# A graph network on one core: VectorE's order in the attention stage, and 15 picked columns in the first relational layer

## The chip, the cores and the metric

The kernel runs on one core of a Trainium2 chip. The metric is the device time of one execution in microseconds (us), given as the median of several executions. The engines are called PE (TensorE: matrix products and transposes), DVE (VectorE), ACT (ScalarE), POOL (GpSimd, which here issues the indirect DMAs that gather rows) and SP (SyncE, which issues the other DMAs). PSUM is the memory into which TensorE writes; it has eight banks of 512 float32 numbers per partition.

## The reference

A graph of 3125 nodes with 16 features each and 103125 directed edges, sorted by target node, goes through four residual blocks, each followed by a layer norm: two graph convolutions, four rounds of an edge-conditioned message passing, two relational convolutions, and one attention layer. The two that the change touches are, in short:

```python
def _rgcn_layer(x, src, dst, edge_type, W, root, bias):      # 16 -> 32, then 32 -> 16 features
    out = x @ root + bias
    for r in range(8):
        mask = (edge_type == r)
        s = segment_sum(x[src] * mask[:, None], dst)
        out = out + (s / clip(segment_sum(mask, dst), 1.0)[:, None]) @ W[r]
    return out

def attention(feat, efeat, W_msg, b_msg, W_attn, b_attn, src, dst):
    w_m = (efeat @ W_msg + b_msg).reshape(E, 16, 16)         # one 16 x 16 matrix per edge
    w_a = (efeat @ W_attn + b_attn).reshape(E, 16, 16)
    e1, e2 = w_m * feat[src][:, :, None], w_a * feat[src][:, :, None]
    ex = exp(e2 - segment_max(e2, dst)[dst])
    attn = ex / segment_sum(ex, dst)[dst]
    return segment_sum(e1 * attn, dst).sum(axis=1)
```

## The kernel before

**Tiling.** The sorted edges lie on 128 partitions with 806 columns, so that a column holds 128 edges and a node's edges follow each other along a partition. The message stages work through 31 chunks of 26 columns, the attention stage through 62 chunks of 13 columns (J3). The loops are written out for the first and last chunks and run in a Fori loop between (over_chunks with two chunks a turn, over_chunks3 with three). Every engine has its own program, and the order of each is written out by hand: an instruction waits for a semaphore's count (wait_ge) and raises another one when it is done (then_inc). Buffers come in pairs or rings, and the same counts say when they are free.

**First relational layer (rgcn1).** A chunk needs 26 rows per partition, one for each edge's source node. Fourteen columns are gathered by POOL from a table in DRAM that holds each node's row for each relation (L735, one indirect DMA a column). The other twelve are picked by TensorE: make_hot (L1582, VectorE) builds rows of ones and zeros, and for each column 15 bf16 matmuls (L1101, 5 blocks of nodes by 3 parts of a float32 number) bring five candidate rows of 16 features. The columns come in two groups of six. VectorE's keep() takes the right candidate: a product with a mask (L1639), a reduction (L1646), and a product that spreads the 16 features over the 8 relations (L1656, by_rel). Then TensorE's by_relation turns three columns at a time (L1226, four blocks, banks 2 and 3), ScalarE copies a block to by_relT (L958), and TensorE multiplies it with the eight relations' matrices (L1236, RW1k, banks 6 and 7); two blocks are turned, then both are multiplied, then the other two. After that TensorE makes the picks of the next chunk. VectorE multiplies the gathered columns by the edges' weights (L1754), then the picked ones out of PSUM (L1758), and sums along the edges of a node with a scan (L1769) and two copies (L1771, L1778). The second relational layer (rgcn2) does the like with nine picked columns. The layers' root products (x @ root) are made by TensorE in bank 4 (rgcn1) before the layer's chunks begin, and added from PSUM (add_dense) when the last chunk is done.

**Attention.** For each column one fp32 product (L1301, scores3) of the edge features with a 17-row weight matrix gives 512 numbers per edge, the scores e2 before their feature (256) and the messages (256), in a ring of six banks. VectorE's score (L1887) multiplies them with the source node's features (POOL's gather of 16 floats a row, L771) into vals. The segment maximum is formed in two runs along the 13 columns: rise (L1898) carries the maximum upward from column to column, beginning with the last column of the chunk before, and level (L1923) carries it downward from column 12. TensorE then makes scores minus maxima (L1314, L1315, diffs3: a product with the unit matrix and one with its negative, into banks 6 and 7, one column first and then six pairs), ScalarE exponentiates them back into vals (L986). When all are there, weigh (L1946) multiplies the messages by the exponentials, and the sums run upward over the columns (add_up, L1932). What comes over from the chunk before is scaled by an exponential (carry, L1952) and added to column 0 (L1956); that exponential (decay, L991) is of the difference of the two chunks' maxima (fall, L1940, on VectorE into drop).

The order on VectorE is that of attend(k), which works on chunk k and chunk k + 1: 13 scores of chunk k + 1, each followed by the upward maximum of the column before; weigh, carry scale and carry add of chunk k; 12 sums of chunk k alternating with 12 downward maxima of chunk k + 1; the peak difference of chunk k + 1. TensorE's body3(k) makes six score columns of k + 1, the seven differences of k, and the other seven score columns.

## Time and profile before

| | |
|---|---|
| median of 3 executions | 7766.22 us (7764.2 to 7766.62) |
| the profiled execution | 7763.14 us |
| its span in the trace | 7761.3 us |
| busy in the span: TensorE | 6323.3 us (81%) |
| VectorE | 6123.4 us (79%) |
| GpSimd | 5364.6 us (69%) |
| ScalarE | 2987.7 us (38%) |
| first relational layer, period of a chunk | about 20 us, 31 chunks |
| attention stage, period of a chunk | about 31.5 us, 62 chunks |

The span runs from the first to the last instruction of the trace, and the profiled time has 1.8 us more around it. Busy time is an average over stages with different limits, so each stage is read by itself below. Times in the rows are us from the span's start; the granted clock (PEclk) is TensorE's, as a share of 2.4 GHz, so that 0.50 is 1.2 GHz. The first relational layer lies at about 4290 to 4900 us, the attention stage at about 5725 to 7670 us.

### The profile page before, as it was taken

How to read it: one execution, taken by the hardware profiler on the slowest of the kernel's cores; microseconds unless marked ns; L12 is line 12 of the kernel's file. 1: busy time of each engine (PE TensorE's matmuls, PEld its weight loads, DVE VectorE, ACT ScalarE, POOL GpSimd, SP SyncE). 2: the span in 40 equal slices, each digit the busy share in tenths (PEclk: the TensorE clock that was granted, in tenths of full speed). 3: DMA queues.
4: the chain of work that ended last, by engine and by line, in shares of the span. 5: the costliest groups of instructions: out<-in, count | busy, mean ns of one | idle time of the engine just before them, and what ended most of it. 6: DMA issues, size and time to landing. Idle time of an engine off the chain costs nothing.

```text
span 7761.3 us, 159575 instructions
## 1 busy us (share of the span) xinstructions
PE 6323.3 (81%) x57231; PEld 4630.8 (60%) x57231; DVE 6123.4 (79%) x10291; ACT 2987.7 (38%) x4196; POOL 5364.6 (69%) x5031
## 2 busy tenths in 40 slices
PE   0999799799799979988997888667768888888883
PEld 0666799677677767776776877666633333333331
DVE  8444588699799969996997666455569999999998
ACT  1565000688688868877884000000001111111112
POOL 1777577667577757767774777677767777777773
PEclk9999799799899989998998666677779999899996
DMA  4554222333333323333333222211124444444444
GB/s 148 144 157 154 47 69 67 87 115 119 91 106 121 112 82 121 112 100 103 114 114 88 54 50 54 40 31 29 27 74 165 165 174 174 173 167 165 165 166 162
DMA packets 357647, 854.91 MB, mean 110 GB/s; under 512 B 170693, under 2 KB 273067, under 8 KB 320487
## 3 DMA queue, kind: packets, MB, share of 16 engines
q1 hardware_dynamic: 201463, 737.15, 26.6%
q0 software_dynamic: 151552, 62.66, 6.8%
q10 hardware_dynamic: 4464, 52.82, 1.6%
q8 instruction: 109, 1.79, 0.1%
q14 instruction: 59, 0.48, 0.0%
HBM read 396.10 MB, written 456.18 MB: 110 GB/s over the span
## 4 chain that ended last, share of the span: by engine, by line
DVE 30%; issue 26%; POOL 20%; PE 15%; ACT 6%; DMA 2%; DVEq 1%; SPq 0%; ACTq 0%; POOLq 0%
POOL arena L735 17%; PE ps L1101 8%; DVE arena L1898 5%; DVE arena L1932 5%; PE ps L1150 4%; DVE arena L1727 3%; ACT ps L914 3%; DVE arena L1946 3%; DVE arena L1734 3%; POOL arena L748 2%; ACT arena L836 2%; DVE arena L1923 2%; DVE arena L1639 2%; DVE arena L1769 2%; PE ps L1048 1%
## 5 line engine op out<-in xcount | busy, mean ns | idle before, releaser
L735 POOL DMA_INDIRECT arena<-table,index x2635 | 2581.2, 980 | 941.5 <-issue 750.5
L1101 PE MATMUL ps<-arena 128*128 128x80 bf16 (+1 forms) x42780 | 2225.8, 216 | 118.1 <-DVE arena L1582 81.0
L1101 PEld LDWEIGHTS ps<-arena 128*128 128x128 bf16 x42780 | 2139.2, 103 | 289.0 <-issue 94.7
L1150 PE MATMUL ps<-kW3s,arena 128*128 128x256 f32 x6448 | 1669.3, 395 | 150.5 <-ACT ps L914 145.5
L771 POOL DMA_INDIRECT arena<-table,index x806 | 1424.3, 1767 | 273.6 <-issue 239.0
L1150 PEld LDWEIGHTS ps<-kW3s,arena 128*128 128x128 f32 x6448 | 1140.9, 190 | 416.2 <-ACT ps L914 264.7
L735 POOL DMA_INDIRECT arena<-rel,index x961 | 1012.3, 1053 | 351.0 <-issue 279.8
L1727 DVE TENSOR_TENSOR arena<-ps,arena 128x512 f32<-128x512 f32 x1612 | 1084.5, 679 | 86.9 <-PE ps L1150 86.9
L1301 PE MATMUL ps<-arena 128*128 128x512 f32 x1612 | 856.2, 689 | 323.9 <-DVE arena L1887 281.2
L1734 DVE TENSOR_REDUCE arena<-arena 128x32 f32<-128x512 f32 x1612 | 1077.5, 675 | 0.0
L836 ACT ACTIVATE arena<-arena,neg_lanes 128x1408 bf16<-128x1408 f16 x496 | 722.7, 1459 | 649.0 <-DMA arena<-pick_index 535.2
L914 ACT ACTIVATE ps<-bias_rows 128x512 f32<-128x512 f32 x1364 | 789.4, 584 | 397.5 <-DVE arena L1727 369.6
L986 ACT ACTIVATE arena<-ps 128x256 f32<-128x256 f32 x434 | 245.9, 566 | 1685.3 <-PE ps L1315 1685.3
L1301 PEld LDWEIGHTS ps<-arena 128*128 128x128 f32 x1612 | 348.4, 222 | 821.0 <-issue 424.7
L843 ACT ACTIVATE arena<-arena 128x1408 bf16<-128x1408 bf16 x496 | 674.4, 1361 | 0.0
L1639 DVE TENSOR_TENSOR arena<-ps,pick_mask 128x480 f32<-128x480 f32 (+1 forms) x620 | 377.4, 635 | 360.5 <-PE ps L1101 342.9
L1887 DVE TENSOR_TENSOR arena<-ps,arena 128x512 f32<-128x512 f32 x806 | 546.1, 684 | 16.6 <-PE ps L1301 9.8
L1932 DVE SCALAR_TENSOR_TENSOR arena<-arena 128x512 f32<-128x512 f32 x744 | 552.3, 742 | 2.6
L1314 PE MATMUL ps<-arena,ident 128*128 128x256 f32 x868 | 448.9, 599 | 54.0 <-DVE arena L1923 16.4
L1315 PE MATMUL ps<-arena,neg_ident 128*128 128x256 f32 x868 | 418.3, 563 | 0.0
L1582 DVE TENSOR_SCALAR arena<-arena,lanes 128x1536 bf16<-128x1536 f16 (+2 forms) x620 | 364.2, 652 | 52.0 <-DMA arena<-pick_index 52.0
L1898 DVE SCALAR_TENSOR_TENSOR arena<-arena 128x256 f32<-128x256 f32 x806 | 383.8, 476 | 6.5
(309 smaller groups left out, 5695.6 us busy)
## 6 DMA issues: line engine op xcount, KB each, us to landing
arena<-h_dram SPq DMA_DIRECT2D x124, 1664.0 KB
sum_rows<-arena SPq DMA_DIRECT2D x62, 3328.0 KB, 11.2
peak_rows<-arena SPq DMA_DIRECT2D x62, 1664.0 KB, 12.9
arena<-table,index POOLq DMA_INDIRECT x3441, 5.7
h_dram<-arena ACTq DMA_DIRECT2D x31, 1664.0 KB
arena<-pick_index SPq DMA_DIRECT2D x124, 352.0 KB
sums<-arena SPq DMA_DIRECT2D x186, 208.0 KB
sums<-arena SPq DMA_DIRECT2D x62, 416.0 KB
```

The source lines that it names most:

```text
L735: nc.gpsimd.indirect_dma_start(r[:, u * C:(u + 1) * C], None, tables[st], bass.IndirectOffsetOnAxis(index[:, s, u:u + 1], 0))\
L771: nc.gpsimd.indirect_dma_start(xrows[s][:, u * 16:(u + 1) * 16], None, table16, bass.IndirectOffsetOnAxis(index3[:, s, u:u + 1], 0)).then_ ...
L836: nc.scalar.activation(far_off[near % 2][:, 0:m * P], pick_in[s][:, 0:m * P], ACT.Abs, bias=neg_lanes[:, near:near + 1]).then_inc(off_made, 1)
L843: nc.scalar.activation(hot[s][:, near - 1, 0:m * P], far_off[(near - 1) % 2][:, 0:m * P], ACT.Relu, bias=1.0, scale=-1.0).then_inc(hot_mad ...
L914: nc.scalar.activation(ps[:, W_BANKS[ring(W_RING, s, i)], :], bias_rows[:, :, :].rearrange("p a b -> p (a b)"), ACT.Copy).then_inc(bias_in, 1)
L1101: mm = nc.tensor.matmul(to, hot[s][:, near, c * P:(c + 1) * P], part[:, near, :], start=(near == 0 and q == 0), stop=(near == NEAR - 1 and ...
L1150: m = nc.tensor.matmul(ps[:, b, j * CC:(j + 1) * CC], h2s[s][:, (2 * i + j) * P:(2 * i + j + 1) * P], kW3s[:, :], start=False, stop=(j == ...
L1301: nc.tensor.matmul(ps[:, u % RING, :], efTs[s][:, u * P:(u + 1) * P], Wcat.rearrange("p a b -> p (a b)"), start=True, stop=True).then_inc( ...
L1727: v.tensor_tensor(prod[i % 3].rearrange("p t (o i) -> p t o i", o=16), ps[:, W_BANKS[ring(W_RING, s, i)], :].rearrange("p (t o i) -> p t o ...
L1734: v.tensor_reduce(sin3[:, :, 2 * i - 1:2 * i + 1].rearrange("p o t -> p t o"), prod[(i - 1) % 3].rearrange("p t (o i) -> p t o i", o=16), ...
L1898: v.scalar_tensor_tensor(out=peak[s][:, u, :], in0=before, scalar=flag3[s][:, 1, u:u + 1], in1=vals[s][:, u, 0:CC], op0=ALU.add, op1=ALU.m ...
L1932: v.scalar_tensor_tensor(out=vals[s][:, u, :], in0=vals[s][:, u - 1, :], scalar=flag3[s][:, 0, u:u + 1], in1=vals[s][:, u, :], op0=ALU.mul ...
```

## The change

**First relational layer.** It picks 15 columns in three groups of five instead of 12 in two of six, so 11 columns are gathered and TensorE makes 225 pick matmuls a chunk. A third bank is needed for the picks: bank 4, in which the root product lay until the end of the layer. So ScalarE copies the root product to SBUF (root_rows) ahead of the chunks, TensorE waits for that copy (root_out), and VectorE adds it from there (add_root, in both relational layers). by_relation now works in five blocks of three columns; each block is turned before the block ahead of it is multiplied, and the two slots of by_relT and of the transposes' banks alternate over chunks too, since five is odd. The spread of three columns that lie in two groups waits for the later group. The larger buffers are laid out anew.

**Attention.** The table of node rows for the gather holds each row twice (32 floats instead of 16, VectorE's tensor_copy into feat), POOL gathers 32 floats a column, and score takes two columns in one instruction (seven calls, the last for one column); `scored` counts calls, and FREED says which call freed a bank of the ring. The peak difference is made by TensorE, as two more matmuls after diffs3 into bank 7, and the decay's exponential reads PSUM and adds the boundary flag as its bias. VectorE's order in attend(k) changes: three score calls and two upward maxima of chunk k + 1, weigh of k, carry scale and carry add of k each between two upward maxima of k + 1, four more score calls with one upward maximum behind each, four sums of k alternating with the last four upward maxima of k + 1, eight sums with eight downward maxima, and four downward maxima by themselves.

The core of the diff (renamed counts, buffer layout and rgcn2's constants left out):

```diff
-PICK["rgcn1"] = (12, 2)
+PICK["rgcn1"] = (15, 3)
+TURN = 3
+BLOCKS1, BLOCKS2 = RP // TURN, PICK["rgcn2"][0] // TURN
...
+            banks = {"plain": range(groups), "mlp": (2, 3), "weighted": [b for b in (0, 1, 2, 4) if b != 2 or C32[st]]}[STAGES[st][2]]
...
-                    nc.gpsimd.indirect_dma_start(xrows[s][:, u * 16:(u + 1) * 16], None, table16,
+                    nc.gpsimd.indirect_dma_start(xrows[s][:, u * 32:(u + 1) * 32], None, table32,
...
+                act.wait_ge(dense_done, d + 1)
+                _, width, bank = DENSE[d][1][0]
+                for t0, num, piece in dense_all(bank, width):
+                    nc.scalar.activation(root_rows[:, t0 * width:(t0 + num) * width].rearrange("p (t c) -> p t c", c=width), piece,
+                                         ACT.Copy).then_inc(root_out, 1)
...
-                nc.scalar.activation(decay, drop, ACT.Exp).then_inc(decay_exp, 1)
+                nc.scalar.activation(decay, ps[:, 7, 0:CC], ACT.Exp, bias=flag3[s][:, 1, 0:1]).then_inc(decay_exp, 1)
...
                     pe.wait_ge(y_taken, base + -(-NT // per))
+                    pe.wait_ge(root_out, roots_out(d))
...
-                        for b in range(4):
-                            pe.wait_ge(spread, k * 2 + (b // 2 + 1))
-                            if not known(k) or k * 4 + b >= 2:
-                                pe.wait_ge(turned_out, k * 4 + (b - 1))
-                            for j in range(RP // 4):
-                                mm = nc.tensor.transpose(ps[:, 2 + b % 2, j * P:(j + 1) * P], by_rel[s][:, RP // 4 * b + j, :], ident[:, :])
-                            mm.then_inc(turned, 1)
-                            if b % 2 == 0:
-                                continue
-                            for c in (b - 1, b):
-                                pe.wait_ge(turned_out, k * 4 + (c + 1))
+                        for b in range(BLOCKS1 + 1):
+                            if b < BLOCKS1:
+                                at_ = (s + b) % 2
+                                pe.wait_ge(spread, k * 3 + ((TURN * b + TURN - 1) // 5 + 1))
+                                if not known(k) or k * BLOCKS1 + b >= 2:
+                                    pe.wait_ge(turned_out, k * BLOCKS1 + (b - 1))
+                                for j in range(TURN):
+                                    mm = nc.tensor.transpose(ps[:, 2 + at_, j * P:(j + 1) * P], by_rel[s][:, TURN * b + j, :], ident[:, :])
+                                mm.then_inc(turned, 1)
+                            if b:
+                                at_ = (s + b - 1) % 2
+                                pe.wait_ge(turned_out, k * BLOCKS1 + b)
...
+            FREED = [g - 2 if g >= RING // 2 else (0 if g == 0 else g - RING // 2) for g in range(TWOS)]
+
             def scores3(k, s, us):
                 for u in us:
-                    back_ = RING if u >= RING else (1 if u == 0 else J3 - RING)
-                    if not known(k) or k * J3 + u - back_ >= 0:
-                        pe.wait_ge(scored, k * J3 + (u - back_ + 1))
+                    if u % 2 == 0 and (u >= RING or not known(k) or k):
+                        pe.wait_ge(scored, k * TWOS + FREED[u // 2])
...
+                    if g == 1 and (not known(k) or k >= 1):
+                        pe.wait_ge(decay_exp, k)
...
+                pe.wait_ge(risen_exp, k * TWOS + (TWOS - 1))
+                nc.tensor.matmul(ps[:, 7, 0:CC], ident[:, :], peak[(s - 1) % R3][:, J3 - 1, :], start=True, stop=False)
+                nc.tensor.matmul(ps[:, 7, 0:CC], neg_ident[:, :], peak[s][:, 0, :], start=False, stop=True).then_inc(dropped, 1)
...
+            def add_root(d, y, width):
+                dve.wait_ge(root_out, roots_out(d))
+                step(v.tensor_tensor(y, y, root_rows[:, 0:NT * width].rearrange("p (t c) -> p t c", c=width), ALU.add))
...
-                add_dense(7, a, 4, 32)
+                add_root(7, a, 32)
...
-            v.memset(stat[:, 2, :], 0.0).then_inc(table_ready, 1)
+            v.tensor_copy(feat[:, :, 0:32].rearrange("p t (a c) -> p t a c", a=2),
+                          X[:, :, :].unsqueeze(2).broadcast_to([NP, NT, 2, 16])).then_inc(table_ready, 1)
...
-            def score(k, s, u):
+            def score(k, s, g):
+                u, n = 2 * g, min(2, J3 - 2 * g)
+                dve.wait_ge(wa_ready, k * J3 + (u + n))
+                v.tensor_tensor(vals[s][:, u:u + n, :].rearrange("p u (b o) -> p (u b) o", o=16),
+                                ps[:, u % 6:u % 6 + n, :].rearrange("p u (b o) -> p (u b) o", o=16),
+                                xrows[s][:, u * 32:(u + n) * 32].unsqueeze(2).broadcast_to([P, n * 32, 16]),
                                 ALU.mult).then_inc(scored, 1)
...
-            def fall(k, s):
-                dve.wait_ge(leveled, k * UP + UP)
-                v.scalar_tensor_tensor(out=drop, in0=peak[(s - 1) % R3][:, UP, :], scalar=flag3[s][:, 1, 0:1],
-                                       in1=peak[s][:, 0, :], op0=ALU.add, op1=ALU.subtract).then_inc(dropped, 1)
...
             def attend(k, s):
...
+                added = iter(range(1, J3))
                 if more:
-                    scores_and_peaks(k + 1, s1)
+                    ready_for_scores(k + 1, s1)
+                    score(k + 1, s1, 0)
+                    score(k + 1, s1, 1)
+                    rise(k + 1, s1, 0)
+                    score(k + 1, s1, 2)
+                    rise(k + 1, s1, 1)
                 weigh(k, s)
-                for u in range(1, J3):
+                if more:
+                    rise(k + 1, s1, 2)
+                scale_carry(k, s)
+                if more:
+                    rise(k + 1, s1, 3)
+                add_carry(k, s)
+                if more:
+                    rise(k + 1, s1, 4)
+                    for g in range(3, TWOS):
+                        score(k + 1, s1, g)
+                        rise(k + 1, s1, g + 2)
+                    for u in range(TWOS + 2, J3):
+                        add_up(k, s, next(added))
+                        rise(k + 1, s1, u)
+                for n, u in enumerate(added):
                     add_up(k, s, u)
                     if more:
-                        level(k + 1, s1, UP - u)
+                        level(k + 1, s1, UP - 1 - n)
                 if more:
-                    fall(k + 1, s1)
+                    for u in range(UP - 1 - (UP - (TWOS - 3)), -1, -1):
+                        level(k + 1, s1, u)
```

## Rows read from the trace of the kernel before

**Rows 1.** Busy time by stretch: from:to, length, PE, PEld, DVE, ACT, POOL, PEclk, DMA, GB/s.

```profile
4290.00:4895.00 605.00, 496.80 (x6503) 471.35 (x6503) 372.53 (x504) 59.08 (x122) 476.51 (x444) 0.69 0.21 52
5750.00:7643.00 1893.00, 1567.23 (x3240) 631.41 (x3238) 1870.18 (x3241) 262.91 (x539) 1407.89 (x822) 0.91 0.45 169
```

**Rows 2.** Timeline of VectorE, one attention period: start, duration, engine, line, operation, [idle before].

```profile
6506.73 1.06 DVE L1898 SCALAR_TENSOR_TENSOR arena<-arena 128x256 f32<-128x256 f32 x2
6507.71 3.62 DVE L1946 TENSOR_TENSOR arena<-arena 128x3328 f32<-128x3328 f32 x1
6511.25 0.68 DVE L1952 TENSOR_TENSOR arena<-arena 128x512 f32<-128x512 f32 x1
...
6512.77 0.75 DVE L1932 SCALAR_TENSOR_TENSOR arena<-arena 128x512 f32<-128x512 f32 x1
6513.44 0.48 DVE L1923 SCALAR_TENSOR_TENSOR arena<-arena 128x256 f32<-128x256 f32 x1
6513.84 0.75 DVE L1932 SCALAR_TENSOR_TENSOR arena<-arena 128x512 f32<-128x512 f32 x1
...
6525.60 0.49 DVE L1940 SCALAR_TENSOR_TENSOR arena<-arena 128x256 f32<-128x256 f32 x1
6526.04 1.29 DVE L1887 TENSOR_TENSOR arena<-ps,arena 128x512 f32<-128x512 f32 x2
...
6539.16 3.62 DVE L1946 TENSOR_TENSOR arena<-arena 128x3328 f32<-128x3328 f32 x1
```

**Rows 3.** Timeline of VectorE at the start of the attention stage.

```profile
5726.35 6.98 DVE L1923 SCALAR_TENSOR_TENSOR arena<-arena 128x256 f32<-128x256 f32 x12
```

**Rows 4.** Timeline of VectorE in the first relational layer, two weighted copies.

```profile
4615.56 1.04 DVE L1754 TENSOR_TENSOR arena<-arena,weight 128x448 f32<-128x448 f32 x1 [8.02 <-DMA arena<-rel,index]
...
4635.63 1.13 DVE L1754 TENSOR_TENSOR arena<-arena,weight 128x448 f32<-128x448 f32 x1 [6.68 <-DMA arena<-rel,index]
```

**Rows 5.** Timeline of TensorE and VectorE, from picks to transposes of one chunk.

```profile
4352.57 9.20 PE L1101 MATMUL ps<-arena 128*128 128x80 bf16 x180
...
4362.00 0.66 DVE L1639 TENSOR_TENSOR arena<-ps,pick_mask 128x480 f32<-128x480 f32 x1 [2.55 <-PE ps L1101]
4362.57 0.64 DVE L1646 TENSOR_REDUCE arena<-arena 128x96 f32<-128x480 f32 x1
4363.48 0.96 DVE L1656 TENSOR_TENSOR arena<-arena 128x768 f32<-128x768 f32 x1 [0.26 <-DVE arena L1646]
4364.57 1.19 PE L1226 MATMUL ps<-ident,arena 128*128 128x128 f32 x6 [2.81 <-DVE arena L1656]
```

**Rows 6.** Timeline of TensorE in a later chunk; then busy time by stretch.

```profile
4602.54 1.54 PE L1226 MATMUL ps<-ident,arena 128*128 128x128 f32 x6 [4.12 <-DVE arena L1656]
...
4604.18 2.77 PE L1236 MATMUL ps<-RW1k,arena 128*128 128x32 f32 x12
...
4610.80 8.17 PE L1101 MATMUL ps<-arena 128*128 128x80 bf16 x180
...
4614.82 3.36 PE L1101 MATMUL ps<-arena 128*128 128x80 bf16 x89
...
4605.00:4606.00 1.00, 1.00 (x7) 1.00 (x6) 1.00 (x3) 0.00 (x0) 0.80 (x1) 0.50 0.10 16
4616.00:4617.00 1.00, 1.00 (x33) 1.00 (x30) 1.00 (x2) 0.00 (x0) 0.69 (x2) 1.00 0.14 19
```

**Rows 7.** Timeline of TensorE's score matmuls in the attention stage, six columns each.

```profile
5725.49 5.39 PE L1301 MATMUL ps<-arena 128*128 128x512 f32 x12 [2.36 <-DVE arena L1887]
...
6506.87 7.93 PE L1301 MATMUL ps<-arena 128*128 128x512 f32 x12 [4.83 <-DVE arena L1887]
...
6538.31 7.57 PE L1301 MATMUL ps<-arena 128*128 128x512 f32 x12 [4.63 <-DVE arena L1887]
...
6569.73 7.12 PE L1301 MATMUL ps<-arena 128*128 128x512 f32 x12 [4.62 <-DVE arena L1887]
```

**Rows 8.** Timeline of ScalarE in the attention stage, a period's last exponential.

```profile
6527.71 0.60 ACT L986 ACTIVATE arena<-ps 128x512 f32<-128x512 f32 x1 [1.52 <-PE ps L1315]
```

More of the change, by code:

```diff
@@ L315, in build @@
         LAST = (N3 - 1) % R3
-        xrows = [carve(P, J3 * 16) for _ in range(R3)]
+        xrows = [carve(P, J3 * 32) for _ in range(R3)]
         efTs = [carve(P, J3 * P) for _ in range(R3)]
@@ L320, in build @@
         flag3 = [carve(P, 2, J3) for _ in range(R3)]
-        drop = carve(P, CC); decay = carve(P, CC)
+        decay = carve(P, CC)
         carry = carve(P, 2, CC)
@@ L436, in dense_all, with roots_out @@
                 yield t0, n, ps[0:NP, bank + t0 // per, 0:n * width].rearrange("p (t c) -> p t c", c=width)
+        def roots_out(d):
+            return sum(len(list(dense_all(bank, width))) for i in range(7, d + 1) for _, width, bank in DENSE[i][1])
         block = ctx.enter_context(nc.Block())
@@ L446, in gather_base @@
             return [16 * cols * (HALF + 1), 16 * cols * HALF]
+        C32 = [PICK_C.get(name, C) == 32 for name, C, _ in STAGES]
         def pick_groups(st):
@@ L451, in pick_groups @@
             per = -(-m // groups)
-            return [(g, CH - m + g * per, min(per, m - g * per), (2 if STAGES[st][2] == "mlp" else 0) + g) for g in range(groups)]
+            banks = {"plain": range(groups), "mlp": (2, 3), "weighted": [b for b in (0, 1, 2, 4) if b != 2 or C32[st]]}[STAGES[st][2]]
+            return [(g, CH - m + g * per, min(per, m - g * per), banks[g]) for g in range(groups)]
         def hots_of(st):
@@ L760, in gather3 @@
                 if not known(k) or k >= R3:
-                    pool.wait_ge(scored, k * J3 - (R3 - 1) * J3)
+                    pool.wait_ge(scored, k * TWOS - (R3 - 1) * TWOS)
                 if not known(k):
@@ L1331, in _ @@
             pe.wait_ge(sums_made, N3 * (J3 - 1))
-            pe.wait_ge(scored, N3 * J3)
+            pe.wait_ge(scored, N3 * TWOS)
             pe.wait_ge(peaked, N3 * J3)
@@ L1894, in rise @@
                 before = peak[s][:, u - 1, :] if u else peak[(s - 1) % R3][:, UP, :]
-                dve.wait_ge(scored, k * J3 + (u + 1))
+                if u % 2 == 0:
+                    dve.wait_ge(scored, k * TWOS + (u // 2 + 1))
                 if u or not known(k) or k:
@@ L1908, in scores_and_peaks @@
                     dve.wait_ge(rows_stored[s], third_of(k) * 32)
-                for u in range(J3):
-                    for j, (u0, u1) in enumerate(FIRST_X):
-                        if first and u == u0:
-                            dve.wait_ge(x_first[j], 16 * (u1 - u0))
-                    score(k, s, u)
-                    if u:
-                        rise(k, s, u - 1)
-                rise(k, s, UP)
             def level(k, s, u):
```

112 lines of the change are left out of this document (59 added, 53 removed).

## The prediction

> **What bounds the kernel now.** I read four views, in this order: the busy times by stretch, VectorE's instructions in order of time in the attention stage, TensorE's and ScalarE's in the same place, and all engines in single column chunks of the first relational layer. All durations are of the profiled execution (span 7761.3 us, 7763.1 us with what lies around it), 3.1 us under the median of 7766.2.
>
> The attention stage is VectorE's: it works 1870 of 1893 us, TensorE 1567 [rows 1]. One period of its loop is 31.45 us, from one weighing product (L1946) to the next [rows 2]. Starts, not durations, count there, since an instruction begins before the one in front has ended when it needs nothing from it: a downward maximum in alternation takes 0.40 us of the period, a sum 0.67, a score 0.61 or a little less [rows 2]. An instruction that needs its predecessor's result starts later: twelve downward maxima in a row took 6.98 us, 0.58 each [rows 3]. The difference, 0.19, is what alternation is worth, once per dependent pair. The period is then 13 scores 7.8, 13 maxima upward 5.3, the weighing 3.54, carry scale and carry add 1.52, 12 sums and 12 downward maxima 12.8, the peak difference (L1940) 0.44.
>
> In the first relational layer no engine is near full: in 605 us TensorE is busy 497, VectorE 373, GpSimd 477, at a mean granted clock of 0.69 [rows 1]. Two things set its period of 20.07 us (first weighted copy to first weighted copy [rows 4]), nearly at the same length. One is GpSimd's 14 gathers per chunk: VectorE waits 8.0 and 6.7 us for them. The other is a ring between TensorE and VectorE: picks of the next chunk, mask, reduction, spread by relation (L1656), transposes (L1226), products (L1236), picks again. In one chunk the picks took 9.2 us, and the transposes began 2.8 us after their end [rows 5]; from the first transposes to the next picks it is 8.26 us, and those picks took 8.17 [rows 6]. The ring alone is 19.2 to 20.3 us long. Cutting gathers frees only the first of the two.
>
> **Attention, VectorE's share.** Six pairs of score calls become single calls. From two sizes of the same operation, 3328 elements in 3.54 us and 512 in 0.61 [rows 2], an element costs 1.04 ns and a start 0.07, so a merged pair saves 0.07, six 0.41 us. (Bounds: nothing, and 0.14 a pair if a start from PSUM is twice that.) The peak difference leaves VectorE: 0.44, and 0.11 by which it waited for the maximum in front. The last two upward maxima no longer wait on each other: 0.19. Carry scale and carry add get a maximum between them and each neighbour: 1.52 becomes 1.2, 0.32. Against it: only eight downward maxima still find a sum to alternate with, since four sums go beside upward maxima 9 to 12; the last four run in a row, 4 x 0.19 = 0.77. Net 0.41 + 0.55 + 0.19 + 0.32 - 0.77 = 0.70 us per period; 60 periods: 42 us.
>
> The Trainium skill, VectorE: DVE Perf Modes, section "The TRN2 errata — SBUF-src ops pay a fixed extra latency per instruction", puts the start of an operation that reads PSUM at 120 cycles against 58 from SBUF; at the page's 0.96 GHz six merges would save 0.75 us a period, by estimate 20 us more over the stage than my 0.41. The rows speak against it: a whole 512-element score takes 0.61 us, less than 512 + 120 of those cycles [rows 2].
>
> **Attention, the new wait.** The weighing of chunk k used to come 13.6 us after the last downward maximum of k; now three score calls and two maxima stand between, 3 x 1.14 + 2 x 0.40 = 4.2 us. It waits for the last exponential, and everything later on VectorE is queued behind it. Count from the end of a chunk's last score call. VectorE: one maximum and four pairs of sum and maximum, 4.6; eight pairs of 1.06, 13.1; four maxima in a row, 15.4; then 4.2: the weighing is wanted at 19.6. TensorE first owes six score columns of the next chunk, 12 matmuls in 5.2 us at the high clock [rows 7], until 5.3; then the first difference, 0.86, and six of 4 x 0.43 = 1.72 (pitch from the same 12), each not before its maxima. VectorE holds the fourth wide one to 13.2; the last two, whose maxima now come at double pace, follow at TensorE's own pace and end at 18.6; the exponential takes 0.60 [rows 8]: ready at 19.3. The slack is 0.3 us. At the low clock it goes: once the six columns end after 7.4 instead of 5.3, TensorE stays behind to the end. Before, those 12 matmuls took 7.93, 7.57 and 7.12 us in three successive periods, behind idle times of 4.6 to 4.8 us [rows 7]; the excess over 5.39 is half of the time spent at the low clock. In the new order TensorE is idle, by the same count, 2.2 us before the thirteenth column (it waits for the fourth score call) and 2.9 after it, so I expect the same clock. Those three lengths give stalls of 0.5, 0.1 and 0: mean 0.2, 60 x 0.2 = 13 us. Bounds: none, and 1 us a period.
>
> The two difference matmuls for the decay (0.86 us) and their exponential fall beside VectorE's weighing, 3.5 us before the carry needs them; uncovered they would cost 1.5 a period. Gathering 32 floats a row leaves the number of gathers; GpSimd works 1408 of 1893 us there [rows 1], so even a tenth more stays hidden. At the ends of the stage the first weighing comes 7 us sooner with that much less scored behind it, the last waits 9 longer: +2. The table copy of 800 elements stands where a small fill stood: under +1, from the 768-element product of 0.96 [rows 5]. **Attention: -42 + 13 + 3 = -26 us.**
>
> **First relational layer.** GpSimd falls to 11/14 of its gathers, about 15.8 us a chunk. The ring gets longer. From the end of the picks: the third group's mask 0.23 later, 0.48 to the next start, reduction 0.56, wait 0.27, spread 0.82, transposes 0.13 later: 2.5 us (five columns, scaled from the six of [rows 5]; the first three transposes fit in before). Four more blocks of transposes, 12 x 0.214 = 2.6, and 30 product matmuls, 30 x 0.214 = 6.4; that pitch from 12 in 2.77 us at a granted clock of 0.50 [rows 6]. Their copies by ScalarE are hidden, because a block is now copied while TensorE works on its neighbour; before, two such waits stood in the 8.26. Picks: 45 more. Late in the picks the granted clock is 1.00 and the pitch (3.36 - 0.2)/88 = 0.036 [rows 6], so the 45 take 1.6, on 8.17 for the 180: 9.8 (9.3 to 10.8 for other chunks). Sum 21.3. The high clock lasts past the picks into the transposes (six took 1.19 in one chunk, 1.54 in another [rows 5, 6]); longer picks push that further: -0.5, giving 20.8. VectorE's other work (hot rows of 1920 elements, weighted copies, scan) lies beside TensorE's products and picks, which end later. So +0.75 x 30 = 22 us. Ahead of the first picks TensorE now waits for ScalarE's copy of the root product, two pieces of up to 0.6 like [rows 8]: 1.2, and 45 picks more 1.6: +3; the last chunk ends without a late gather: -2. In the second layer the like wait lies beside gathers: 0. The larger relation table and its copies by ScalarE in the preamble lie off the path: 0 (1 us uncovered). **Layer: +23 us**, bounds 0 and +45 (by the picks' 9.3 to 10.8 and 0 to 1 us of high clock in the transposes).
>
> **Sum.** 7766.2 - 26 + 23 = 7763 us.
>
> **Rivals.**
> Slower: TensorE becomes the attention stage's bound by way of the exponentials. Place: the weighing's wait. Point: six score columns ending later than 7.4 us. For it: a slack of 0.3, and three lengths that lie at the edge or beyond. Against: waits of TensorE further on absorb most of the excess. At 1 us a period 60 - 13 = +47: 7810 us. The same sign has the two-column call saving nothing (the change does not do what it says): +25, 7788.
> Faster, moderate: the wait never shows (-13), or the ring stays at about 20.1 because the clock is up for more of the transposes (-22), or both: 7728 to 7750 us. The page's dearer PSUM start would give 7743; as a mechanism of the score calls it has 0.03 of this case's chance.
> Faster, large: the less broken ring keeps the clock high through transposes and products, and GpSimd sets 15.8 us: (20.8 - 15.8) x 30 = 150 less, 7613 us. Against it: TensorE was busy without a gap in the products, and the granted clock was 0.50 all the same [rows 6].
>
> **How the numbers follow.** 0.2% of this kernel, 15.5 us, is about what a measurement can tell from no change. Gain and loss nearly cancel: forecast 7763, from 7751 to 7782, chance 0.44. Slower, by the late exponentials or an idle merge, 7782 to 7810: 0.24. Faster, moderate: 0.28; large: 0.04. Range 7728 to 7797: it takes in the moderate rival and the lower half of the slower one.
>
> **What would show it.** Right: attention periods of 30.7 to 31.3 us, the weighing waiting 0 to 0.5 us for ScalarE's exponential; relational periods of 20.4 to 21.2 us, no VectorE wait for gathers, TensorE idle about 2 us between its first and second block of transposes. Wrong: two-column scores at 1.2 us; waits over 0.5 us before the weighing; relational periods under 20 us.

## The result, and the profile after

The changed kernel takes 7665.55 us (median of 4 executions, 7664.19 to 7671.36) against 7766.1 before: a ratio of 0.9872, interval 0.9855 to 0.9889, some 100 us less. The forecast was 7763 us, with a range of 7728 to 7797: the time lies 62 us below the range.

The traces say where the 98.9 us of span went. The first relational layer, from its first scan to its last, fell from 603.4 to 545.4 us (4296.06 to 4899.45 before, 4296.94 to 4842.38 after): 58 us, where 23 us more were forecast. Everything from the second relational layer's last scan to the end of the span, the attention stage that is, fell from 2107.5 to 2065.9: 42 us, where 26 were forecast. What lies between moved by less than 1 us.

Busy time by stretch of the changed kernel, with the columns of [rows 1]; the stretches are the two stages, then a time of products in two chunks:

```profile
4290.00:4840.00 550.00, 496.44 (x8138) 487.36 (x8138) 424.65 (x600) 75.67 (x154) 375.10 (x352) 0.81 0.22 58
5689.00:7565.00 1876.00, 1573.86 (x3529) 708.98 (x3528) 1852.87 (x2862) 278.18 (x549) 1596.13 (x827) 0.89 0.47 175
...
4598.00:4601.00 3.00, 3.00 (x32) 3.00 (x30) 2.86 (x6) 1.48 (x3) 2.24 (x2) 1.00 0.07 11
4562.00:4566.00 4.00, 4.00 (x22) 4.00 (x23) 2.17 (x4) 0.91 (x2) 3.23 (x5) 0.50 0.09 12
```

TensorE's busy time in the relational layer is the same to 0.4 us (496.44 against 496.80), with a quarter more instructions (8138 against 6503): the granted clock rose from 0.69 to 0.81. In some chunks the transposes and products now run at the full clock, in others at half, as before [rows 6].

TensorE's timeline of those two chunks, from the second block's transposes to the next picks:

```profile
4558.19 0.55 PE L1245 MATMUL ps<-ident,arena 128*128 128x128 f32 x3 [1.68 <-DVE arena L1685]
4558.57 0.82 PE L1254 MATMUL ps<-RW1k,arena 128*128 128x32 f32 x6
...
4563.50 2.61 PE L1254 MATMUL ps<-RW1k,arena 128*128 128x32 f32 x12
4565.92 9.82 PE L1118 MATMUL ps<-arena 128*128 128x80 bf16 x225
...
4597.71 0.55 PE L1245 MATMUL ps<-ident,arena 128*128 128x128 f32 x3 [1.86 <-DVE arena L1685]
4598.09 0.75 PE L1254 MATMUL ps<-RW1k,arena 128*128 128x32 f32 x6
...
4600.94 1.60 PE L1254 MATMUL ps<-RW1k,arena 128*128 128x32 f32 x12
4602.38 0.81 PE L1118 MATMUL ps<-arena 128*128 128x80 bf16 x18
```

The same work takes 7.7 us in the first (4558.19 to 4565.92) and 4.7 us in the second (4597.71 to 4602.38). Ahead of both TensorE stands for 1.7 to 1.9 us, waiting for the second of VectorE's three spreads (L1685); before, it stood 2.8 to 4.1 us there, for the first of two [rows 5, 6]. Which clock a chunk gets does not follow from its own standing: the longer one, 1.86 us, lies ahead of the fast chunk.

VectorE's waits from 4400 to 4800 us tell the second difference. First a line of the kernel before (engine, line waited for: total us, times, longest):

```profile
DVE arena L1754 <- DMA arena<-rel,index: 136.1, 20, 8.0
```

and of the changed kernel:

```profile
POOL pace L742 <- DVE arena L1783: 42.3, 14, 3.8
DVE arena L1668 <- PE ps L1118: 41.9, 42, 2.2
PE ps L1245 <- DVE arena L1685: 39.5, 22, 1.9
DVE arena L1787 <- PE ps L1254: 27.2, 16, 2.1
```

The wait for gathers [rows 4] is gone. GpSimd now waits for VectorE, and VectorE and TensorE wait for each other: the ring alone sets the period, as forecast, but it is 18.2 us long and not 20.8.

In the attention stage, VectorE and then ScalarE and TensorE of one period, to be held against [rows 2, 7, 8]:

```profile
6512.87 2.59 DVE L1947 SCALAR_TENSOR_TENSOR arena<-arena 128x256 f32<-128x256 f32 x5
6515.81 2.36 DVE L1918 TENSOR_TENSOR arena<-ps,arena 128x1024 f32<-128x1024 f32 x2 [0.35 <-issue]
...
6520.06 3.61 DVE L1962 TENSOR_TENSOR arena<-arena 128x3328 f32<-128x3328 f32 x1
6523.60 0.47 DVE L1930 SCALAR_TENSOR_TENSOR arena<-arena 128x256 f32<-128x256 f32 x1
6523.99 0.68 DVE L1971 TENSOR_TENSOR arena<-arena 128x512 f32<-128x512 f32 x1
6524.59 0.47 DVE L1930 SCALAR_TENSOR_TENSOR arena<-arena 128x256 f32<-128x256 f32 x1
...
6519.10 0.60 ACT L1002 ACTIVATE arena<-ps 128x512 f32<-128x512 f32 x1 [1.12 <-PE ps L1336]
...
6500.31 7.59 PE L1320 MATMUL ps<-arena 128*128 128x512 f32 x12 [2.92 <-DVE arena L1918]
```

The last exponential ends at 6519.70 and the weighing (L1962) begins at 6520.06: a slack of 0.36 us, where 0.3 was counted, although TensorE's six score columns took 7.59 us. But this period follows on the loop's turn, and the 0.35 us for which VectorE stands there (at 6515.81) is that slack. In the next period the weighing begins as soon as the exponential has ended:

```profile
6550.60 3.62 DVE L1962 TENSOR_TENSOR arena<-arena 128x3328 f32<-128x3328 f32 x1
...
6549.96 0.60 ACT L1002 ACTIVATE arena<-ps 128x512 f32<-128x512 f32 x1 [1.12 <-PE ps L1336]
```

So it is in two of three periods of the loop: the slack is used up, and the weighing hardly waits, 0.05 us in the mean of the loop.

### The profile page after: what moved, and what is told of

Same layout as the page of the kernel before. It is cut to its first block, busy times and chain, and to the rows that moved or that the text cites. A ratio compares the mean times of both kernels' runs of the same rounds, so it can differ in the third digit from the quotient of the medians.

```text
span 7662.4 us, 162908 instructions
## 1 busy us (share of the span) xinstructions
PE 6314.6 (82%) x59153; PEld 4718.8 (62%) x59153; DVE 6127.7 (80%) x9949; ACT 3019.9 (39%) x4230; POOL 5459.5 (71%) x4938
## 4 chain that ended last, share of the span: by engine, by line
issue 25%; PE 24%; DVE 22%; POOL 18%; ACT 6%; DMA 2%; DVEq 1%; SPq 0%; ACTq 0%; POOLq 0%
POOL arena L745 15%; PE ps L1118 7%; PE ps L1167 4%; DVE arena L1756 3%; PE ps L1320 3%; ACT ps L924 3%; DVE arena L1930 3%; DVE arena L1763 3%; POOL arena L758 2%; PE ps L1335 2%; PE ps L1336 2%; PE ps L1254 2%; ACT arena L846 2%; DVE arena L1668 2%; DVE arena L1798 2%
## 5 line engine op out<-in xcount | busy, mean ns | idle before, releaser
L745 POOL DMA_INDIRECT arena<-table,index x2635 | 2595.9, 985 | 940.4 <-issue 749.2
L1118 PE MATMUL ps<-arena 128*128 128x80 bf16 (+1 forms) x44175 | 2262.3, 215 | 120.1 <-DVE arena L1611 81.1
L1118 PEld LDWEIGHTS ps<-arena 128*128 128x128 bf16 x44175 | 2174.8, 102 | 291.4 <-issue 97.5
L781 POOL DMA_INDIRECT arena<-table,index x806 | 1611.1, 1999 | 251.9 <-issue 228.7
L1756 DVE TENSOR_TENSOR arena<-ps,arena 128x512 f32<-128x512 f32 x1612 | 1086.6, 680 | 86.8 <-PE ps L1167 86.8
L745 POOL DMA_INDIRECT arena<-rel,index x868 | 910.5, 1049 | 328.8 <-issue 255.1
L1918 DVE TENSOR_TENSOR arena<-ps,arena 128x1024 f32<-128x1024 f32 x434 | 490.6, 1142 | 17.2 <-PE ps L1320 9.2
L1335 PE MATMUL ps<-arena,ident 128*128 128x256 f32 x868 | 418.9, 564 | 7.6 <-DVE arena L1930 7.5
L1611 DVE TENSOR_SCALAR arena<-arena,lanes 128x1920 bf16<-128x1920 f16 (+2 forms) x620 | 371.4, 664 | 56.2 <-DMA arena<-pick_index 56.1
```

The lines of the kernel that those rows point to most:

```text
L745: nc.gpsimd.indirect_dma_start(r[:, u * C:(u + 1) * C], None, tables[st], bass.IndirectOffsetOnAxis(index[:, s, u:u + 1], 0))\
L781: nc.gpsimd.indirect_dma_start(xrows[s][:, u * 32:(u + 1) * 32], None, table32, bass.IndirectOffsetOnAxis(index3[:, s, u:u + 1], 0)).then_ ...
L1118: mm = nc.tensor.matmul(to, hot[s][:, near, c * P:(c + 1) * P], part[:, near, :], start=(near == 0 and q == 0), stop=(near == NEAR - 1 and ...
L1335: nc.tensor.matmul(to, ident[:, :], vals[s][:, u0:u0 + n, 0:CC], start=True, stop=False)
L1756: v.tensor_tensor(prod[i % 3].rearrange("p t (o i) -> p t o i", o=16), ps[:, W_BANKS[ring(W_RING, s, i)], :].rearrange("p (t o i) -> p t o ...
```

## The experiments

The clock and the relational period of all kernels, in one table. The period is the mean distance between the starts of the layer's 31 scans; the clock is the mean granted from 4400 to 4760 us. e2 and e5 leave out three gathers a chunk and so are no versions of the kernel; the fillers compute nothing that is used. The times of before, e1, after and e7 are medians of four executions or more, those of the others are of a single one; the kernel before took 7755 to 7767 us beside them.

| kernel | columns picked | blocks | gathers | TensorE's filler | period us | clock | time us |
|---|---|---|---|---|---|---|---|
| before | 12 | in pairs | 14 | | 20.1 | 0.68 | 7766.1 |
| e1 | 12 | in pairs | 14 | | 19.9 | 0.68 | 7716.1 |
| e2 | 12 | in pairs | 11 | | 18.4 | 0.72 | 7673.21 |
| e3 | 12 | one ahead | 14 | | 20.1 | 0.69 | 7717.74 |
| e5 | 12 | one ahead | 11 | | 18.2 | 0.74 | 7669.31 |
| e4 | 15 | in pairs | 11 | | 20.5 | 0.76 | 7734.49 |
| e6 | 15 | one ahead | 14 | | 19.8 | 0.78 | 7706.5 |
| after | 15 | one ahead | 11 | | 18.2 | 0.80 | 7665.55 |
| e7 | 15 | one ahead | 11 | 40, where it stands | 15.8 | 1.00 | 7595.0 |
| e13 | 15 | one ahead | 11 | 16, where it stands | 16.0 | 0.95 | 7593.26 |
| e14 | 15 | one ahead | 11 | 40, on the path | 19.9 | 0.82 | 7711.94 |

### e1, the attention change alone

```diff
-PICK["rgcn1"] = (15, 3)
+PICK["rgcn1"] = (12, 2)
```

with by_relation in pairs of blocks, as in the kernel before (the edits for that are left out here).

> The attention change alone: in the first relational layer 12 picked columns in two groups, transposes and products in pairs of blocks and 14 gathers a chunk, as before; the root copy and all of the new attention stage stay. If the two parts add up, as the stages in the changed kernel's trace say (attention 42 us less, relational layer 57 us less), this takes about 7724 us and the relational period is 20.1 us. If the new relational layer helped the attention stage (or the root copy costs), it is off that by over 5 us.

7716.1 us, against 7762.49 of the kernel before beside it: ratio 0.9944, interval 0.9927 to 0.996. The attention part alone is worth 46 us. In the traces the stage from the last scan of the second relational layer on takes 2063.9 us in e1 (5648.52 to 7712.4) and 2065.9 in the changed kernel: the new relational layer does nothing for it, and the two parts can be read apart. The time is 8 us under the expectation; 5 of them lie in the relational layer, which from its first scan to its last takes 598.4 us here and 603.4 before.

### e2 to e6, what shortened the relational period

e2, beside e1 (the counts that are waited for follow, and are left out here):

```diff
+GATHERS = {"rgcn1": 11}
...
-                        for u in range(u0, u1):
+                        us = range(u0, u1)
+                        if name in GATHERS:
+                            us = (list(us) + [19, 20, 21])[:GATHERS[name]]
+                        for u in us:
```

> As e1, but three of the 14 gathers of a chunk in the first relational layer are left out (the rows of three columns stay those of earlier work). Three theories of why the relational period fell to 18.2 us. Gathers: VectorE stood at its wait for gathers with the next chunk's mask, reduction and spread queued behind it, so TensorE stood too and its granted clock fell; here the wait goes, so the period falls by 1.5 us or more, to 18.6 or less, and the stage's granted clock rises from 0.69 to 0.75 or more. Pairs: what counts is that blocks are turned ahead of the products; here they are not, so the ring of 19 to 20 us stays, clock about 0.70. Picks: only the longer run of 225 picks holds the clock up; here there are 180, so 19 to 20 us and about 0.70.

e3, beside e1: by_relation with each block turned ahead of the products of the block before, as in the changed kernel, for four blocks.

> As e1, but with the blocks turned one ahead of the products (four blocks). 14 gathers set at least 19.9 us, so all theories expect a period of 19.9 to 20.2 us. The pairs theory expects a stage clock of 0.75 or more; the gathers and the picks theory about 0.70.

e4, beside the changed kernel: by_relation in pairs of blocks for five blocks.

> The changed kernel with its five blocks worked in the old order (turn two, multiply both, turn two, multiply both, turn and multiply the last). Gathers theory: within 0.7 us of 18.2, since only two or three waits for a copy come back. Pairs theory: 20 us or more, clock about 0.70. Picks theory: within 0.7 us of 18.2, clock about 0.80.

e5 is e3 with three gathers fewer, e6 the changed kernel with three gathers more, into columns that nobody reads.

> As e2 (12 picked columns, three of 14 gathers left out), but with the blocks turned one ahead of the products. With 15 columns this order was worth 2.3 to 2.6 us a period (20.5 in pairs, 18.2 piped); of that about 0.6 is the lone fifth block's uncovered copy, which 12 columns do not have, and the rest the clock. If the order lifts the clock by leaving TensorE no gap between blocks, the period falls from 18.4 to 17.3 or less and the clock rises from 0.73 to 0.78 or more. If it is the lone block alone that counts, 18.0 to 18.5 us and 0.73.

> The changed kernel with three gathers a chunk that nobody needs (14 instead of 11). If GpSimd's gathers set the period of the kernel before, this has it again: 19.9 to 20.2 us instead of 18.2, and the clock falls by itself to about 0.75, because TensorE waits. If the longer picks and the order gave the gain, it stays near 18.2.

No single theory stands. 14 gathers set 19.8 to 20.1 us whatever TensorE does (before, e1, e3, e6). Without three of them the old kernel's ring is not the 19.2 to 20.3 us that I had counted, but 18.4 (e2), at a clock of 0.72 where the gathers theory asked for 0.75. Its chunks take 17.7 and 19.9 us by turns: the long ones are as counted, in the short ones the clock is up for a part of the transposes and products. The kernel before has such chunks too. I had put the ring together from the slow parts of others, one of which [rows 6] also stood for gathers, with the next chunk's mask queued behind. This one of the kernel before takes 17.5 us from picks to picks:

```profile
4372.47 7.89 PE L1101 MATMUL ps<-arena 128*128 128x80 bf16 x180
4383.16 0.87 PE L1226 MATMUL ps<-ident,arena 128*128 128x128 f32 x6 [2.81 <-DVE arena L1656]
...
4390.01 2.25 PE L1101 MATMUL ps<-arena 128*128 128x80 bf16 x31
```

With 15 columns in pairs the period is 20.5 us, in most chunks 20.8, which is the forecast to the tenth, though partly by chance, since e4 has a wait that the count did not have. Turning one ahead is worth 2.3 us with five blocks and 0.2 with four (e5 against e2, as the theory of the lone fifth block has it). e4's timeline shows why there is a difference at all:

```profile
4559.97 0.55 PE L1245 MATMUL ps<-ident,arena 128*128 128x128 f32 x3 [1.85 <-DVE arena L1687]
...
4566.38 0.88 PE L1245 MATMUL ps<-ident,arena 128*128 128x128 f32 x3
4567.85 1.49 PE L1256 MATMUL ps<-RW1k,arena 128*128 128x32 f32 x6 [0.58 <-ACT arena L974]
```

The fifth block has no partner, and TensorE stands a second time, 0.58 us, for its copy. Some chunks of e4 have the full clock from the second block's transposes to the next picks, as the fast chunk of the changed kernel above:

```profile
4479.87 0.55 PE L1245 MATMUL ps<-ident,arena 128*128 128x128 f32 x3 [1.85 <-DVE arena L1687]
...
4485.95 1.28 PE L1118 MATMUL ps<-arena 128*128 128x80 bf16 x18
```

That is 6.1 us, against 4.7 (4597.71 to 4602.38). So 1.4 of the 2.3 us are the order itself, at the same clock; the rest goes with the clock, 0.76 against 0.80.

### e7, e13, e14: TensorE's standing and its clock

e7, in by_relation after the first block's transposes (e13: 16 instead of 40):

```diff
+                            if b == 0:
+                                p0, p1 = (a.rearrange("p a b -> p (a b)") for a in table_p[0:2])
+                                for j in range(40):
+                                    nc.tensor.matmul(ps[:, 5, 0:80], p0[:, 0:P], p1[:, 0:80], start=True, stop=True)
```

e14: the same 40 matmuls behind the last product, ahead of the next chunk's picks.

> The changed kernel with 40 bf16 matmuls of 80 columns (1.4 us at the high clock, 2.7 at the low one) that nobody reads, after the first block's transposes, where TensorE stands for about 2 us for VectorE's spread. If that standing lets the clock fall, the clock stays up, the stage's mean is 0.90 or more and the period 17.3 us: 26 us less than the changed kernel. If the clock falls for the float32 transposes and products themselves, it is 0.81 as before and the period 18.2 to 18.9, since at the low clock the filler is longer than the gap.

> As e7 with 16 filler matmuls instead of 40 (0.6 us at the high clock), so that TensorE still stands for about 1.5 us where the changed kernel has it stand 2.1. If any standing of that order lets the clock fall, the period stays near 18.2 us and the clock near 0.81; if the clock follows the length of the standing, it is between: 0.85 to 0.95 and 16.5 to 17.8 us.

> The changed kernel with the same 40 matmuls where TensorE does not stand: between the last product and the first pick of the next chunk, so they add up to 1.4 us to the ring and leave the standing of about 2 us as it is. If the standing is what lets the clock fall, the clock stays at 0.80 to 0.84 and the period is 18.9 us or more. If the amount of work per period is what counts, the clock rises as in e7, to 0.93 or more, and the period is 17.2 + 1.4 = 18.6 us or less.

e7 takes 7595.0 us, a ratio of 0.9786 to the kernel before beside it (0.977 to 0.9803): 70 us less than the changed kernel, where 26 were expected, since the period at the full clock is shorter than the 17.3 us counted. Its timeline:

```profile
4521.88 0.54 PE L1245 MATMUL ps<-ident,arena 128*128 128x128 f32 x3 [1.28 <-DVE arena L1689]
4522.26 1.60 PE L1250 MATMUL ps<-arena 128*128 128x80 bf16 x40
4523.74 0.55 PE L1245 MATMUL ps<-ident,arena 128*128 128x128 f32 x3
...
4526.97 1.60 PE L1258 MATMUL ps<-RW1k,arena 128*128 128x32 f32 x12
4528.41 8.23 PE L1118 MATMUL ps<-arena 128*128 128x80 bf16 x225
...
4400.00:4760.00 360.00, 333.64 (x7051) 327.81 (x7051) 312.21 (x445) 54.37 (x111) 287.48 (x267) 1.00 0.23 67
```

The last row is its busy time by stretch: the granted clock is 1.00 throughout. The period of most chunks is 16.0 us, where GpSimd's 11 gathers set it: VectorE waits for them again, 22 us in the 350 from 4400 to 4750, and comes late to the first block, for which TensorE stands 1.28 us in the row above. The first chunks, without that wait, take 15.1 us: the ring at the full clock. The mean of 15.8 us is that of the large rival. What the filler cures is the standing, not a lack of work: e14 gives TensorE the same matmuls in a place where it doesn't stand, and the clock stays at 0.82:

```profile
4524.52 0.55 PE L1245 MATMUL ps<-ident,arena 128*128 128x128 f32 x3 [1.86 <-DVE arena L1688]
...
4530.10 2.61 PE L1254 MATMUL ps<-RW1k,arena 128*128 128x32 f32 x12
4532.52 2.85 PE L1264 MATMUL ps<-arena 128*128 128x80 bf16 x40
...
4400.00:4760.00 360.00, 326.59 (x5625) 321.73 (x5622) 255.31 (x362) 44.13 (x90) 223.69 (x217) 0.82 0.20 56
```

In e13 TensorE stands 0.6 to 1.1 us behind 16 filler matmuls. Most chunks take 15.1 us at the full clock, in three of 26 it falls, and the mean is 0.95. Behind the first block TensorE stands 1.6 to 1.9 us in the changed kernel, 0.6 to 1.1 in e13 and not at all in e7, and the clock is 0.80, 0.95 and 1.00. e13 alone was expected at 16.5 us or more; it came to 16.0.

### e8, e12: the slack ahead of the weighing

e8 moves one score call:

```diff
                 if more:
-                    ready_for_scores(k + 1, s1)
-                    score(k + 1, s1, 0)
                     score(k + 1, s1, 1)
...
                     for u in range(UP - 1 - (UP - (TWOS - 3)), -1, -1):
+                        if u == 0 and (not known(k) or k + 2 < N3):
+                            ready_for_scores(k + 2, (s + 2) % R3)
+                            score(k + 2, (s + 2) % R3, 0)
                         level(k + 1, s1, u)
```

> The changed kernel with the first score call of the next chunk put between the last two of the four downward maxima in a row. It breaks one dependent pair (0.13 us a period: 0.52 in a row, 0.40 in alternation) and delays the last downward maximum by 1.0 us. The last pair's difference starts on TensorE 1.7 us after that maximum is done, so the delay is hidden and the stage is 8 us shorter. If it is not hidden, the weighing waits, up to 1 us a period: 0 to 50 us longer.

7667.31 us, no gain. VectorE's weighing and ScalarE's last exponential:

```profile
6517.15 3.63 DVE L1962 TENSOR_TENSOR arena<-arena 128x3328 f32<-128x3328 f32 x1 [0.24 <-ACT arena L1002]
...
6516.52 0.60 ACT L1002 ACTIVATE arena<-ps 128x512 f32<-128x512 f32 x1 [1.12 <-PE ps L1336]
```

The exponential ends at 6517.12, the weighing begins at 6517.15: it waits, and what the broken pair saved is lost there. The maximum's delay was hidden; what I had not counted is that the weighing itself was now wanted earlier than TensorE's chain allows. In two of three periods the changed kernel had no slack to give: VectorE and the chain of differences are nearly equal bounds at 30.72 us.

e12 is e7 and e8 together, with 8 and 12 unused transposes in TensorE's two waits for score calls.

> e7 and e8 together, with fillers in the attention stage too: TensorE makes 8 and 12 float32 transposes that nobody reads in its two waits for score calls. In e8 the weighing waited 0.3 us a period for the last exponential and the period stood at 30.72, with TensorE's six score columns at the low clock. If the low clock is what makes the exponentials late, the clock is above 0.95 here, that wait is gone, and the period is 30.6: 8 us less than e7, some 7587 us. If not, the period is 30.7 or more.

7585.26 us, ratio 0.9771 (0.9755 to 0.9788), the shortest of all. The clock in the attention stage is 1.00 and the period 30.47 us, 0.25 less than after; 0.13 of it is the broken pair, and most of the rest the loop's turn (last section). With TensorE's score columns at the high clock the weighing no longer stands for the exponentials, as it did for 0.24 us in e8:

```profile
6528.71 3.63 DVE L1974 TENSOR_TENSOR arena<-arena 128x3328 f32<-128x3328 f32 x1
...
6528.08 0.60 ACT L1002 ACTIVATE arena<-ps 128x512 f32<-128x512 f32 x1 [1.12 <-PE ps L1340]
```

They end at 6528.68, only 0.03 us ahead of it, as in nearly all periods of e12's loop, so the next thing to move would meet the same wall.

### e9 to e11: the attention change's parts, undone one at a time

e9 brings fall back behind the last level and drops TensorE's two matmuls; e10 splits each score call; e11 has the order of the kernel before (scores with the maxima that they allow, weigh, scale_carry, add_carry, sums alternating with downward maxima).

> The changed kernel with the peak difference back on VectorE, behind the last downward maximum, and the decay's exponential from SBUF as before; the two matmuls are gone. If VectorE alone sets the stage, its period grows by the instruction's own 0.44 us and by the 0.11 for which it stands on the maximum in front, less the 0.05 by which the end of that row costs more now: 30.72 to 31.2 us, 30 us in all. If TensorE's two matmuls and the exponential behind them hold the weighing or the carry back in the changed kernel, the loss is smaller by that.

> The changed kernel with each two-column score as two instructions of one column at the same place. By the sizes in the trace a merge saves 0.07 us: the period grows by 0.41 to 31.1 us, 25 us in all. By the dearer start of the Trainium skill's page VectorE: DVE Perf Modes it would be 0.75 us a period and 45 us.

> The changed kernel with VectorE's old order in the attention stage (all scores, each followed by the maxima that it allows; weighing, carry scale, carry add; sums alternating with downward maxima), two-column scores and the difference on TensorE kept. By the trace's pitches: seven upward maxima in a row with their predecessor at 0.58 instead of 0.40, +1.24 us; carry scale and add 1.52 instead of 1.20, +0.31; no downward maxima in a row, -0.53: the period grows by 1.0 to 31.7 us, 61 us in all. If the merge and the moved difference are all that counts, it stays at 30.7.

The mean distance of the weighings within the loop was 31.56 us before and 30.72 after; it is 31.27 in e9, 31.16 in e10 and 31.28 in e11. The moved difference is worth 0.55 us, the merge 0.44, the order 0.56; the single times are 7697.72, 7687.79 and 7693.75 us. The three don't add up to the 0.84 of the whole because merge and order need each other: two columns from one call give two maxima in a row, six such pairs more than in the kernel before, and at 0.13 us each these cost 0.8 us in e11, more than the merge saves. e11 came 0.4 us short of its expectation: the maxima in a row start 0.53 us apart there, and not 0.58, and the turn of the loop, 0.13 us a period in the changed kernel, is gone.

## Why the prediction was wrong

**What bounds the kernel**: right for the attention stage, where VectorE works 1853 of 1876 us after the change, and half right for the relational layer: with 14 gathers its period is 20 us whatever else is changed (e1, e3, e6), but the ring behind them was 18.4 us long (e2) and not 19.2 to 20.3.

**The merge, the difference, the carry**: right. 0.41 forecast, 0.44 measured (e10); 0.55 and 0.55 (e9); the carry's two instructions start 0.60 us ahead of what follows them, 1.20 together, as counted. By the rule of the Trainium skill (VectorE: DVE Perf Modes, "The TRN2 errata — SBUF-src ops pay a fixed extra latency per instruction") the merge would have been 0.75; the measurement decides against it.

**Four maxima in a row**: mis-sized. 0.77 was counted from [rows 3]; the five at 6512.87 take 2.59 us, 0.53 from start to start, so the excess over 0.40 is 0.53 us in four. [Rows 3] is a chunk that is written out ahead of the loop, and the downward maxima of the written-out chunks of the changed kernel show 0.59 again. Why those of the loop are cheaper is open.

**The stall at the weighing**: 13 us forecast, some 3 came (0.05 us in each of 60 periods). TensorE's side was counted right: six score columns take 7.59 us, and the last exponential ends 19.4 us behind the start of the six, for 19.3. The excess at the low clock was absorbed, as the text had allowed: TensorE runs all its differences without a gap and stands for no maximum. The slack went another way, to the cheaper maxima, since VectorE comes to the weighing 0.24 us sooner than counted.

**The attention stage's sum**: 42 us less in the trace, for 26. Sixty distances between weighings fell by 48 us in all, for 42 less 13; the two ends cost 7 us, for 3, since the first weighing comes only 3.8 us sooner, for 7 (it waits 4.3 us for its exponential), and the last distance grows by 10.4, for 9.

**The relational layer**: the step that failed is the term of -0.5 us, "the high clock lasts past the picks into the transposes", bounded by 1 us. The other terms are near the trace: by the mean of 24 chunks, those with picks from 4347 to 4770 us, the picks take 9.6 us for 9.8, and from their end to the second block it is 2.2 us for 2.5. But four blocks and 30 products take 6.5 us for 9.0 less 0.5: 4.7 in 7 chunks, 6.5 to 7.8 in the others. There the clock was the miss, 2.0 of the 2.6 us by which the period was overestimated. In 30 periods 2.6 us are 78 of the 97 us between forecast and time; the attention stage has 16 of the others.

**Why the clock was misjudged**: I had read that TensorE was busy without a gap in the products and had 0.50 all the same [rows 6], and took that as evidence that a less broken ring would not hold the clock up. The row was right and the reading wrong: a stretch without a gap does not tell why its clock is low, and that one followed on a standing of 4.1 us ahead of the transposes. From 4400 to 4800 us TensorE stood 72 us for VectorE's spread before, 59 in e2, 64.5 in e5 and 39.5 after. A part of the fall is the wait for gathers on VectorE, with the next mask behind it, which e2 and e5 lack. The larger part is the third group: with two groups of six TensorE stands 2.8 us behind the last pick (e2, e5), because the first spread comes behind the last group's mask; with three of five the first block is turned at once, and 1.6 to 1.9 us are left ahead of the second. e7 and e14 differ in the place of 40 matmuls alone and show that in the changed kernel the standing, not the amount of work, holds the clock down. The Trainium skill, TensorE: Matmul & The Clock Gate, section "A second HAM failure mode: psum-queue depth-cycling", tells of a kernel whose clock alternates between the two levels because TensorE stands for short times between groups of matmuls; this trace agrees, with 1.6 to 1.9 us in every 18.

**The rivals**: the large one (0.04 of chance) had the right mechanism; it was realised by half in the changed kernel, and wholly, with GpSimd as the bound at 16.0 us in most chunks, only in e7, with the gap filled. The chance was too low because I had shut it out by one stretch of one chunk.

## What to carry to other kernels

Where TensorE's products stand between waits, look at what it did ahead of a slow stretch, not in it: a standing of under 2 us in a period of 18 cost 2.4 us a period here (e7), more than the standing itself, and 16 to 40 unused matmuls in the gap bought it back. A ring's length put together from the slow parts of several chunks is too long; read whole periods, the shortest too, and leave the cause of the other wait out to see what is behind it (e2). And merging two instructions is worth little by itself where each was the other chain's spacer: order and merge have to be planned together.

## What the runs showed of the hardware that I had not expected

An instruction of VectorE that needs the one in front starts 0.51 to 0.59 us after it (256 elements, alternating 0.40). The downward maxima show 0.52 in the loop and 0.59 in the written-out chunks, but that is no rule: the upward maxima of e11 show both in the loop, 0.51 from the first to the second in a row and 0.59 from the second to the third. What decides is open.

```profile
6507.60 0.99 DVE L1930 SCALAR_TENSOR_TENSOR arena<-arena 128x256 f32<-128x256 f32 x2
...
6509.11 1.58 DVE L1930 SCALAR_TENSOR_TENSOR arena<-arena 128x256 f32<-128x256 f32 x3
```

The turn of the loop costs some 0.4 us in the changed kernel, where its last instruction on VectorE needs the one in front (periods of 30.54, 30.63 and 31.00 in turn), and nothing or little in e11 and e12, where it doesn't (31.28 each; 30.43, 30.46 and 30.53). That this need is the cause is not shown.

In the profiled executions of e5, e7, e8 and e12 one attention period near the end was 36.8, 36.1, 37.3 and 39.5 us long: VectorE stood 5.4 to 7.4 us for gathered rows, as it did nowhere else in those loops. In e8:

```profile
7470.30 1.23 DVE L1918 TENSOR_TENSOR arena<-ps,arena 128x1024 f32<-128x1024 f32 x1 [5.46 <-DMA arena<-table,index]
```

A long gather on GpSimd does not explain it by itself, since every period of the changed kernel has one of 11.7 us among others of about 1 us, and VectorE does not wait:

```profile
7422.36 1.36 POOL L781 DMA_INDIRECT arena<-table,index  x1 [0.31 <-issue]
7424.02 11.73 POOL L781 DMA_INDIRECT arena<-table,index  x1 [0.30 <-issue]
7436.06 0.95 POOL L781 DMA_INDIRECT arena<-table,index  x1 [0.30 <-issue]
```

Why the rows came late in that one period is open; the periods told for these kernels leave it out.
